# Latent attention: order of VectorE's work in odd units, one rope product in place of three, and a loop of two rounds written out

### What is the reference?

```python
x = x + _L0_xattn_ref(_layernorm(x, axis=-1), ctx_512, Wq, w_kc_q, w_kc_kv, W_qr, W_kr, Wo)

def _L0_xattn_ref(hidden_q, kv_c, Wq, w_kc_q, w_kc_kv, W_qr, W_kr, Wo):
    q_hk = (hidden_q @ Wq.T).reshape(b, s, H, K)
    q_big = jnp.einsum('bshk,hkq->bshq', q_hk, w_kc_q)
    sin, cos = _rope_tables(l, D_C, kv_c.dtype)
    kv_rope = kv_c * cos[None] + _rotate_half(kv_c) * sin[None]
    q_r = jnp.einsum('bshq,hqr->bhsr', q_big, W_qr)
    k_r = jnp.einsum('bld,hdr->bhlr', kv_rope, W_kr)
    attn = jax.nn.softmax(jnp.einsum('bhsr,bhlr->bhsl', q_r, k_r), axis=-1)
    ctx_c = jnp.einsum('bhsl,bld->bhsd', attn, kv_rope)
    ctx_lat = jnp.einsum('bhsd,hkd->bshk', ctx_c, w_kc_kv)
    return ctx_lat.reshape(b, s, H * K) @ Wo.T
```

### What does the change do?

On VectorE, in odd units, the low part of the first round of queries is now written ahead of the first half of the quotient; even units keep their order. The rope of a piece is one product and one sum: the host hands over the latents with the two halves swapped beside them (128 wide in place of 64) and the two tables side by side, so the latent loads move twice the bytes, and the sum's two operands are the two halves of the products. The middle sixteen units are written out on all five engines.

```diff
 def make_rope(...)
-    rope_t = ctx.enter_context(nc.sbuf_tensor("rope_t", [P, 2, 7, DC], F32))
+    rope_t = ctx.enter_context(nc.sbuf_tensor("rope_t", [P, 7, 2 * DC], F32))
...
-        ta, tb = rope_t[:, 0, 0:n, :], rope_t[:, 1, 0:n, :]
-        c, s = cosN[:, k0:k1, :], sinN[:, k0:k1, :]
-        pool.tensor_tensor(ta, raw[:, k0:k1, :], c, ALU.mult).then_inc(s_prod, 1)
-        pool.tensor_tensor(tb[:, :, 0:H], raw[:, k0:k1, H:DC], s[:, :, 0:H], ALU.mult).then_inc(s_prod, 1)
-        pool.tensor_tensor(tb[:, :, H:DC], raw[:, k0:k1, 0:H], s[:, :, H:DC], ALU.mult).then_inc(s_prod, 1)
-        pool.wait_ge(s_prod, (b * 2 + u) * 3 + 3)
-        pool.tensor_tensor(KV[bk % 4][:, k0:k1, :], ta, tb, ALU.add).then_inc(s_rope, 1)
+        both = rope_t[:, 0:n, :]
+        pool.tensor_tensor(both, raw[:, k0:k1, :], table[:, k0:k1, :], ALU.mult).then_inc(s_prod, 1)
+        pool.wait_ge(s_prod, b * 2 + u + 1)
+        pool.tensor_tensor(KV[bk % 4][:, k0:k1, :], both[:, :, 0:DC], both[:, :, DC:2 * DC], ALU.add).then_inc(s_rope, 1)
...
@@ sync: -with sp.Fori(0, TURNS - 1) as i:        +for i in range(TURNS - 1):
@@ gpsimd, tensor, scalar, vector (each):
-                with pool.Fori(1, TURNS - 1) as i:
+                for i in range(1, TURNS - 1):
...
@@ vector
-                        if done:
+                        if done and not qt % 2:
                             quotient(*done, (0,))
                         if todo:
                             misc(R0 + 2 * u, *todo[0], psM)
+                        if done and qt % 2:
+                            quotient(*done, (0,))
...
-            cosN, sinN = s1("cosN", [P, KT, DC]), s1("sinN", [P, KT, DC])
-            raw = s1("raw", [P, KT, DC])
+            table = s1("rope_table", [P, KT, 2 * DC])
+            raw = s1("raw", [P, KT, 2 * DC])
...
-                    sp.dma_start(cosN[:], src["cosN"]).then_inc(s_tab, 16)
-                    sp.dma_start(sinN[:], src["sinN"]).then_inc(s_tab, 16)
+                    sp.dma_start(table[:], src["rope_table"]).then_inc(s_tab, 16)
                     load_latents(sp, src, raw, s_raw, 0)
...
+    swapped = np.concatenate([a["ctx_512"][..., DC // 2:], a["ctx_512"][..., :DC // 2]], axis=-1)
+    d = {"x": a["x"].reshape(TOK, HID), "ctx": np.concatenate([a["ctx_512"], swapped], axis=-1),
+         "rope_table": np.concatenate(rope_tables(), axis=-1)}
```

More of the change, by code:

```diff
@@ L180, with make_rope @@
 PIECES = ((0, 6), (6, KT))
-def make_rope(nc, sems, ctx, raw, s_raw, cosN, sinN, KV):
-    rope_t = ctx.enter_context(nc.sbuf_tensor("rope_t", [P, 2, 7, DC], F32))
+def make_rope(nc, sems, ctx, raw, s_raw, table, KV):
+    rope_t = ctx.enter_context(nc.sbuf_tensor("rope_t", [P, 7, 2 * DC], F32))
     s_rope = sems("rope")
     s_prod = sems("rope_products")
-    H = DC // 2
     def piece(pool, b, bk, u):
@@ L527, in turn @@
                         load_latents(sp, src, raw, s_raw, i * BODY + k + 2)
-                with sp.Fori(0, TURNS - 1) as i:
+                for i in range(TURNS - 1):
                     turn(i, BODY)
@@ L611, in _ @@
                     step(0, qt, False)
-                with pe.Fori(1, TURNS - 1) as i:
+                for i in range(1, TURNS - 1):
                     for qt in range(QB):
@@ L673, in _ @@
                 turn(0, False)
-                with act.Fori(1, TURNS - 1) as i:
+                for i in range(1, TURNS - 1):
                     turn(i, False)
@@ L763, in _ @@
                 turn(0, False)
-                with dve.Fori(1, TURNS - 1) as i:
+                for i in range(1, TURNS - 1):
                     turn(i, False)
@@ L1666, in perceiver @@
             s_tab = sems("rope_tables")
-            rope, s_rope = make_rope(nc, sems, ctx, raw, s_raw, cosN, sinN, KV)
+            rope, s_rope = make_rope(nc, sems, ctx, raw, s_raw, table, KV)
             with ExitStack() as wctx:
@@ L1695, in loads @@
                         sp.dma_start(w[n][:], src[n]).then_inc(s_w[n], 16)
-                    sp.wait_ge(s_tab, 32)
+                    sp.wait_ge(s_tab, 16)
                 layernorm(nc, sems, "ln0", X, ident, (xnT,), loads=loads, x_load=s_x)
@@ L1803, in layouts @@
     import numpy as np
-    cosN, sinN = rope_tables()
-    d = {"x": a["x"].reshape(TOK, HID), "ctx": a["ctx_512"], "cosN": cosN, "sinN": sinN}
+    swapped = np.concatenate([a["ctx_512"][..., DC // 2:], a["ctx_512"][..., :DC // 2]], axis=-1)
+    d = {"x": a["x"].reshape(TOK, HID), "ctx": np.concatenate([a["ctx_512"], swapped], axis=-1),
+         "rope_table": np.concatenate(rope_tables(), axis=-1)}
     d["wqrT"] = a["L0_xattn_W_qr"].transpose(2, 0, 1)
```

### Where does the old version spend its time?

One profiled execution on the slowest core, in us unless ns is written; L12 is line 12 of the kernel. 1 busy time (PEld: TensorE's weight loads), 2 busy tenths in 40 slices (PEclk: granted clock), 3 DMA queues, 4 the chain that ended last, 5 costly groups with the idle time before them and its releaser, 6 DMA issues. The chain is left out here.

```text
span 1548.8 us, 21250 instructions
## 1 busy us (share of the span) xinstructions
PE 1335.0 (86%) x7128; PEld 985.7 (64%) x7128; DVE 915.1 (59%) x1676; ACT 701.7 (45%) x1318; POOL 917.5 (59%) x620
## 2 busy tenths in 40 slices
PE   6699999999999999886748999976836479999998
PEld 5477777776777776563336888852422348888886
DVE  4777777776777777327964333356768943333333
ACT  1477776676777676301223333323326133333332
POOL 2199999999999999906214555527301025555553
PEclk8799999999999999987969999988977669999999
DMA  8000000000000000000003334310000023443441
GB/s 261 11 10 14 12 12 12 12 12 13 12 12 12 11 12 1 0 14 14 1 32 97 107 107 119 109 38 0 1 28 0 0 79 106 116 116 101 114 119 55
DMA packets 48991, 73.67 MB, mean 48 GB/s; under 512 B 29629, under 2 KB 31933, under 8 KB 48481
## 3 DMA queue, kind: packets, MB, share of 16 engines
q1 hardware_dynamic: 48896, 72.47, 16.5%
HBM read 71.07 MB, written 1.38 MB: 47 GB/s over the span
## 5 line engine op out<-in xcount | busy, mean ns | idle before, releaser
L712 DVE TENSOR_REDUCE la_nm<-la_psS 128x1 f32<-128x400 f32 (+1 forms) x512 | 287.7, 573 | 73.5 <-PE la_psS L466 48.6
L543 POOL TENSOR_TENSOR la_PS<-la_PS,la_PT 128x1024 f32<-128x1024 f32 x128 | 302.8, 2366 | 14.5 <-POOL la_PS L543 0.5
L651 ACT ACTIVATE la_PT<-la_psE 128x512 f32<-128x512 f32 x384 | 228.0, 599 | 169.7 <-PE la_psE L490 154.3
L1264 POOL TENSOR_TENSOR f_hlo<-f_h,f_hhi 128x512 fp32r<-128x512 f32 x116 | 149.7, 1290 | 249.0 <-ACT f_hhi L1412 249.0
L1468 DVE TENSOR_TENSOR f_t<-f_psU,f_cw 128x512 f32<-128x512 f32 x116 | 80.2, 691 | 299.2 <-PE f_psU L1296 299.1
L466 PE MATMUL la_psS<-la_KThi,la_Q 128*128 128x400 f32 (+1 forms) x512 | 177.8, 370 | 22.7 <-DVE la_Q L703 20.9
L1412 ACT ACTIVATE f_hhi<-f_h 128x512 fp32r<-128x512 f32 x116 | 73.3, 632 | 273.3 <-DVE f_h L1473 273.3
L502 PE MATMUL la_psV<-la_PT,KV 128*64 128x256 f32 x1536 | 184.5, 383 | 0.0
L489 PE MATMUL la_psE<-la_Q,la_KThi 128*128 128x512 f32 (+1 forms) x416 | 168.3, 405 | 2.0 <-issue 2.0
L490 PE MATMUL la_psE<-la_Qm,la_KTlo 128*128 128x512 f32 (+1 forms) x416 | 165.1, 397 | 0.0
L502 PEld LDWEIGHTS la_psV<-la_PT,KV 128*64 128x64 f32 x1536 | 105.0, 137 | 62.4 <-issue 16.1
(11 more groups left out here) (310 smaller groups left out, 2580.1 us busy)
## 6 DMA issues: line engine op xcount, KB each, us to landing
f_cw<-f_combine SPq DMA_DIRECT2D x88, 256.0 KB, 3.9
f_Wraw<-in_f_stream SPq DMA_DIRECT2D x58, 384.0 KB, 4.5
raw<-in_ctx SPq DMA_DIRECT2D x16, 384.0 KB
lw_wq<-in_wq SPq DMA_DIRECT2D x1, 2048.0 KB, 18.2
lw_wo<-in_woT SPq DMA_DIRECT2D x1, 2048.0 KB, 21.9
f_cw<-f_combine SPq DMA_DIRECT2D x4, 448.0 KB, 3.6
lw_wkcq<-in_wkcqT SPq DMA_DIRECT2D x1, 1536.0 KB, 13.0
f_cw<-f_combine SPq DMA_DIRECT2D x4, 384.0 KB, 3.8
```

The lines of the kernel that those rows point to most:

```text
L543: pool.tensor_tensor(s[:, 1:3, :], s[:, 1:3, :] if n else t[:, 0:2, :], t[:, 2 + 2 * n:4 + 2 * n, :], ALU.add).then_inc(s_add, 1)
L651: act.activation(weights_of(qt, kt), psE[kt % 3][0:rows(kt), :], ACT.Exp).then_inc(s_ex, 1)
L712: dve.tensor_reduce(nm[:, k, c:c + 1], psS[c % 2][:, 0:min(b, KEYS) - a], AX.X, ALU.max).then_inc(s_mx, 1)
L1264: pool.tensor_tensor(hlo[blk][:, :], h[blk][:, :], hhi[blk][:, :].bitcast(F32), ALU.subtract).then_inc(s_hlo, 1)
```

### How fast was the old version?

| | |
|---|---|
| time, median of 3 runs | 1547.86 us (1547.0 to 1549.3) |
| the profiled execution | 1550.56 us, span 1548.8 us |
| PE busy over the span | 1335.0 us (86%) |
| DVE busy | 915.1 us (59%) |
| ACT busy | 701.7 us (45%) |
| POOL busy | 917.5 us (59%) |
| POOL busy, 150 to 350 us of the span | 190.73 of 200 us |
| PE busy, 150 to 350 us of the span | 194.44 of 200 us |
| granted TensorE clock, 150 to 350 us | 1.00 |

### What did the forecast say?

GpSimd was taken as the limit: 2.2 us from the loop's eight pairs, 3.6 us from six other rope pairs and the 0.63 us turn, about 6.5 us with up to a microsecond for first loads, gave 1541 us, 1534 to 1547.

### What happened to the run time?

Run time stayed within half a per cent, down by 0.32%.

The changed kernel takes 1542.19 us (median of 8 runs, 1541.28 to 1544.88) against 1547.15 us before: a ratio of 0.9968, 95% interval 0.9957 to 0.9978, or 5.0 us. The profiled execution took 1541.28 us, with a span of 1539.1 us. The one profiled before lay 3.4 us above its median, so the two spans, 9.7 us apart, overstate the difference: 4.25 us of it lie up to GpSimd's last addition of the attention and 5.4 us behind it, in work that the change does not touch.

A forecast was written before the change was run, and what follows sets the result against it.

The forecast's parts named there:

- GpSimd is the limit: In the attention's 32 units, GpSimd's records stand almost end to end; TensorE waits 6.1 us for its sum after the last.
- TensorE's own need: TensorE's pair of units: without the 1.1 us stop at odd units it could fall from about 37.0 to 35.9 us.
- The rope's saving: GpSimd's rope of six tiles: one product, 1.92 us to the sum's start against 2.21; 0.3 us less a unit.
- The sum, which might have become slower: GpSimd's rope sum, operands 128 apart: if its slowdown eats the product's saving and loads and written-out code cost, 1552 us; slower 0.07.
- Writing out the loop costs GpSimd: GpSimd's pair before the change takes 37.34 us where written out, 37.01 us in the loop, including some idle time.
- the dearer rate of the written-out units for all: GpSimd's units: the written-out rate taken for every pair, giving 36.74 us a pair.
- the case that the loop's rate holds: GpSimd's units: if they keep the loop's rate though written out, the gain is 9 to 10 us; no separate chance given.
- The first loads: Doubled latent loads ahead of the weights at the start: may cost up to a microsecond; later ones have room.
- The sum: Total of the forecast's terms over the attention: a gain of about 6.5 us.
- The twelve units outside the middle sixteen that have a rope: GpSimd's six pairs with a rope outside the loop: 0.6 us gained each, 3.6 us.
- The middle sixteen: GpSimd's eight pairs of the loop, now written out: 0.27 us gained each, 2.2 us.
- the turn of the loop: GpSimd's idle time of 0.63 us at the loop's turn, expected to go.

### Why was the prediction right?

The kernel became 5.0 us faster (1547.15 to 1542.19 us); forecast were a gain of about 6.5 us and a time of 1541 us between 1534 and 1547. The main cause is the one named: GpSimd sets the pace of the attention's 32 units, and one rope product in place of three takes work off it. With the three products, their tables and the narrow latents put back into the changed kernel, and nothing else, GpSimd's stretch from its first addition to the end of its last grew from 576.9 to 584.3 us and the time to 1548.8 us, slower than before the change.

- **GpSimd is the limit: right.** Before, its additions and products stood almost end to end, and after the change too it has no idle time worth naming between the units. What TensorE gained by VectorE's new order it spent on waiting: its stops for the queries' low part (14.1 us over 13 waits) became waits for GpSimd's rope (11.9 us over 11). Taking that 1.1 us off the pair of 36.8 us leaves about 35.7 us as TensorE's own need, an estimate; 35.9 us was forecast (from 37.0 us, GpSimd's pair, with which TensorE keeps step). With VectorE's old order put back into the changed kernel the time stayed (1541.2 us). So the stops, the largest waits of TensorE's matmuls in the profile before, cost the changed kernel nothing; the new order by itself in the kernel before was not run.
- **The rope's saving: right in kind, a little too large.** Forecast were 0.30 us a unit from three products (2.21 us to the sum's start) to one (1.92 us). The one product came out at 1.85 us, as estimated, and 1.93 us to the sum's start. The sum, which might have become slower with its operands 128 apart, took 1.00 us (1.02 before). But the units that were written out in both kernels became only 0.24 us shorter (18.67 to 18.43 us on average over six units), and a pair took 36.85 us where 36.74 was forecast. This is the term that was mis-sized: 0.28 us came off between the first product and the sum, and the additions ahead of the rope took 0.04 us longer (15.17 to 15.21 us on average over the same six units). As they are as long with the three products put back (15.20 us), that is not the rope's doing; what lengthens them stays open. Putting the three products back cost 0.26 us a unit; over 28 units with a rope, the missing 0.04 to 0.06 us come to 1.0 to 1.7 us, most of the 1.5 us by which the gain fell short. The product's size was taken from GpSimd's own rows (1.02 us for 384 elements, 2.40 us for 1024, so 2.16 ns an element). The Trainium skill's "GPSIMD Engine Reference", section 3.1, lists 4497 ns for a two-input add of 2048 elements in fp32. This trace's slope agrees with that: carried on from 1024 elements it gives 4.61 us, an estimate, 2.5% above.
- **Writing out the loop costs GpSimd: right, and larger than the loop's turns give back.** The forecast took the dearer rate of the written-out units for all. With GpSimd's loop alone put back, its units in the loop took 18.07 and 18.44 us where the changed kernel's take 18.22 and 18.61 us, against 0.3 and 0.4 us lost at its two turns: its stretch was 575.1 us in place of 576.9. With all five loops put back, and the rope and the order kept, the kernel took 1539.2 us, 0.9944 of the kernel before: the faster form. The forecast for the case that the loop's rate holds, a gain of 9 to 10 us, came out at 8.2 by the medians (1547.3 us before, in that set of runs). A part of the written-out form's price lies outside the profiled span: the measured time is 2.1 to 2.2 us above the span in the changed kernel, 1.7 to 1.8 us with all loops. The Trainium skill's "Runtime: NRT & Kernel Launch", section "Instruction fetch mechanics", says that a branch taken to code not yet fetched stalls the engine, as the prefetch is sequential, and that this is one reason why kernels prefer full unrolling where possible. A stop of that kind may be what is seen here (TensorE stood 2.0 us at the turn of its loop in the kernel before, and the profile shows nothing that it waited for), but on the engine that set the pace the loop was the cheaper form, and the measurement decides.
- **The first loads: about right, on the low side.** GpSimd's first addition came 0.9 us later (76.92 for 76.06 us), where up to a microsecond was allowed. Over all profiles, the six kernels with wide latents started it at 76.9 to 78.1 us, the two with narrow ones at 76.1 and 76.6 us, which is 1.2 us between the averages. The rope of the second batch, which waits for its latents to land, started at 38.43 us in place of 36.94; that this is what moves the first addition was not tried by itself.
- **The sum: the total came close, its parts less so.** The twelve units outside the middle sixteen that have a rope gave 3.6 us together, as forecast. But only about 2.9 us of that are the rope's (12 times 0.24); the rest is what the loop's start and end had cost before, and one stall of 0.3 us among GpSimd's additions in the profile before. The middle sixteen gave 1.6 us, after a like stall in the changed kernel's profile, where 2.2 us and 0.6 us for the turn of the loop were forecast. The 0.63 us of idle time at the turn held the 0.24 us that every unit in the loop has, so the turn was worth 0.4 us at most.

What no step of the prediction saw is how the parts depend on each other. The rope alone, with VectorE's old order and all loops, brought no gain by the median (1546.1 us, a ratio of 0.9999, 0.9989 to 1.0009). In its trace GpSimd waits for ScalarE's exponentials before two of the last four units, which have no rope: 1.1 and 1.9 us, because TensorE with its stops had no lead there. The new order removes this: with it added, and all loops kept, GpSimd's last units follow each other without idle time, and its stretch is 574.4 us in place of 579.0. The written-out form hides it, as it slows GpSimd down enough for TensorE to keep its lead: with the new rope, all units written out and VectorE's old order, the last units have no idle time either. Left open is why the times of the rope-alone kernel fell into two groups about 5 us apart (1541.9 to 1544.4 and 1547.8 to 1549.5 us): its profile shows one of the first group only. The difference need not lie in the attention, as what follows GpSimd's last addition took from 883.4 us (that profile) to 890.8 us (the kernel before) over the profiles, without any change to it.

### What carries over to other kernels?

Find the engine whose records stand end to end over the whole stage, and price a change by its work there; a stop on another engine, however large in the list of waits, was worth nothing here until the pacing engine got faster, and then it decided whether the gain arrived. When several changes come together, time them with one taken back at a time: here one of three, the written-out loop, cost 2 to 3 us of what another, the rope, had brought. Compare written-out and looped units of the same kernel on the pacing engine before writing a loop out.

### What did the runs show of the hardware?

GpSimd's additions follow each other more closely in the loop than written out, though each lasts equally long (2.38 us on average in the loop, 2.37 us written out): four additions of 1024 elements took 9.83 us from the first start to the next instruction in the loop, 10.03 us outside. That was seen in the kernel with GpSimd's loop alone put back. Its trace shows the waits in another order in the two forms: written out, a separate semaphore instruction waits for the addition before, and the next addition starts 0.11 us after that instruction (198.37 and 198.48 us) and waits itself for ScalarE; in the loop a register instruction waits for ScalarE while the addition before is still running (232.96 us, the addition since 232.92), and the next addition waits itself for the one before. Whether that is the reason was not tried.

Twice the bytes of latents cost the DMA queues little. The number of packets stayed (48991 before, 48833 after) and those under 512 B fell from 29629 to 3996, as the 64 values of a latent (256 B) came with their swapped halves (512 B); 73.67 MB became 80.08 MB, and the packets of the queue that carries the loads took 17.7% of 16 engines' span in place of 16.5%.
